# Stage 0 and stage 1's norm done by TensorE and ScalarE inside the sort

**Profile.** The page is one execution under the profiler, slowest core; times in us unless marked ns, Lnnn a source line. Parts: engine busy times, 40 slices in busy tenths (PEclk is TensorE's granted clock), DMA queues, the critical chain, the costliest instruction groups (busy, mean ns, idle before and its releaser), DMA issues.

```text
span 2888.0 us, 19046 instructions
## 1 busy us (share of the span) xinstructions
PE 1377.0 (48%) x6550; PEld 631.6 (22%) x6550; DVE 1452.8 (50%) x2087; ACT 627.2 (22%) x983; POOL 845.3 (29%) x902
## 2 busy tenths in 40 slices
PE   1022112998886000000000001088996899978889
PEld 0021112683233000000000000023454322224432
DVE  7999999536757031101110111455614655557566
ACT  1010000116510000000000000164202566640033
POOL 2000000673012787777777776300000000000000
PEclk8555555558987555555555555589997999989989
DMA  9920000000004311111111111001000000000000
GB/s 225 204 43 0 0 0 15 11 14 10 1 21 14 30 43 19 14 19 19 19 19 14 19 19 14 5 1 23 0 1 1 4 1 0 1 6 0 0 1 30
DMA packets 62550, 63.68 MB, mean 22 GB/s; under 512 B 42992, under 2 KB 57216, under 8 KB 60928
## 3 DMA queue, kind: packets, MB, share of 16 engines
q1 hardware_dynamic: 35424, 52.53, 8.8%
q0 software_dynamic: 27040, 10.02, 3.5%
HBM read 21.99 MB, written 40.50 MB: 22 GB/s over the span
## 4 chain that ended last, share of the span: by engine, by line
PE 38%; DVE 23%; POOL 23%; issue 10%; ACT 1%; POOLq 0%; DMA 0%; DVEq 0%; SPq 0%; ACTq 0%
POOL rows L1716 19%; DVE keys L1982 11%; PE bank L817 9%; PE bank L510 8%; PE bank L547 7%; PE bank L450 2%; PE bank L418 2%; POOL tok_end L1733 2%; POOL scratch_start L1708 2%; PE bank L532 2%; DVE x_pair L1327 2%; PE bank L960 1%; PE bank L969 1%; PE bank L543 1%; PE bank L979 1%
## 5 line engine op out<-in xcount | busy, mean ns | idle before, releaser
L1716 POOL DMA_INDIRECT rows<-scratch_row,idx_ring x576 | 565.1, 981 | 175.5 <-issue 175.5
L1376 PE MATMUL bank<-ident,last 128*20 128x128 f32 x3 | 0.8, 410 | 827.5 <-DVEq L1584 827.5
L740 DVE TENSOR_TENSOR hid<-hid,bank 128x512 f32<-128x512 f32 (+1 forms) x320 | 273.0, 895 | 226.7 <-PE bank L532 225.5
L1982 DVE TENSOR_TENSOR keys<-keys 128x1024 f32<-128x1024 f32 (+1 forms) x388 | 353.6, 953 | 7.5
L510 PE MATMUL bank<-wide,weights_odd 64*128 64x512 f32 x896 | 269.3, 683 | 110.6 <-ACT hid L614 109.9
L614 ACT ACTIVATE hid<-bank,weights_odd 128x512 f32<-128x512 f32 x448 | 280.9, 684 | 182.5 <-PE bank L510 180.7
L1549 DVE COPY idx_ring<-src_i 128x32 int32 (+1 forms) x18 | 3.7, 208 | 582.3 <-DMA rows<-scratch_row,idx_ring 582.1
L1860 POOL DMA_INDIRECT keys<-scratch_sorted,weights_odd x128 | 125.6, 981 | 542.5 <-DVEq L2035 499.9
L547 PE MATMUL bank<-hid,weights_odd 128*64 128x512 f32 x896 | 242.3, 621 | 0.5 <-DVE hid L740 0.5
L817 PE MATMUL bank<-wide,weights_even 128*128 128x512 f32 x416 | 185.5, 601 | 1.5 <-issue 1.5
L1376 PEld LDWEIGHTS bank<-ident,last 128*20 128x20 f32 x3 | 0.3, 114 | 828.0 <-DVEq L1584 828.0
(11 more groups left out here) (407 smaller groups left out, 2071.0 us busy)
## 6 DMA issues: line engine op xcount, KB each, us to landing
scratch_sums<-wide SPq DMA_DIRECT2D x12, 2048.0 KB, 72.6
rows<-scratch_row,idx_ring POOLq DMA_INDIRECT x576, 2.4
scratch_sums<-sums SPq DMA_DIRECT2D x18, 384.0 KB, 2.6
scratch_start<-wide SPq DMA_DIRECT2D x2, 2048.0 KB, 16.8
a_dst_e<-scratch_start SPq DMA_DIRECT2D x1, 4096.0 KB, 12.9
keys<-scratch_sorted,weights_odd POOLq DMA_INDIRECT x136, 2.3
x_pair<-in_x SPq DMA_DIRECT2D x1, 2048.0 KB, 8.0
edge_i<-in_L_ffn_edge_index SPq DMA_DIRECT2D x1, 2048.0 KB, 13.1
```

The lines of the kernel that those rows point to most:

```text
L740: v.tensor_tensor(blocks, blocks, bank[4 + b][:, :].unsqueeze(1).broadcast_to([P, KS, 512]), ALU.mult).then_inc(S("scaled"), 1)
L1716: g.indirect_dma_start(out=rows[:, b, c, :], out_offset=None, in_=row_d[:, :], in_offset=at(idx_ring[:, b, c:c + 1])).then_inc(s_gath[b], 16)
L1982: m = v.tensor_tensor(o, p, q, op)
```

**Timings so far.**

| | us |
|---|---|
| median of three runs | 2901.96 (2898.69 to 2910.04) |
| the profiled execution | 2889.67 |
| its span, first to last instruction | 2888.0 |
| the sort's steps on DVE | 31.0 to 479.3 |
| the search | 479.3 to 514.9 |
| stage 0 after the sort, with stage 1's norm | 514.9 to 660.1 |
| stage 1's network, then stage 2 | 660.1 to 809, to 898 |
| mean granted TensorE clock | 0.704 |

**Computes.**

```python
# stage 0, on p = _ln_c(x) (norm over channels), per image b
a = p @ Wa + ba;  b = p @ Wb + bb;  g = sigmoid(p @ Wg + bg)
ab = einsum('bijk,bikl->bijl', a, b)       # one 64x64 product per row i
x = x + ((g * ab) @ Wo + bo)
# stage 1, on n = _ln_t(tokens): top 2 of 8 experts by a router
logits = n @ router_w.T;  combine = top-2 softmax, renormalised
out = n;  for e: out = out + combine[:, e] * (gelu(n @ w1[e] + b1[e]) @ w2[e] + b2[e])
x = x + out
# stage 2: 3x3 block-circulant convolution of _ln_c(x), added to x
# stage 3: graph attention over edge_index (2 x 262144, plus a loop per token):
#   segment_max and segment_sum over dst, then an expert network of the scores
```

**Modification.** Stage 0 is written anew so that it fits between the sort's transposes.

- **Two images side by side.** The rows of image 0 lie on partitions 0 to 63 and those of image 1 on 64 to 127. `Wg`, `Wa`, `Wb`, `Wo` are loaded twice, once for each half. Where one matmul did one image, a pair of matmuls on different row halves and column halves of PE does both, into the two halves of one bank (`QUAD`).
- **`l0_first`** (PE) and `l0_first_scalar` (ACT) do gate, `a`, `b` and the first half of the products before k = 12, the second half behind DVE's first multiplication. Biases come from ACT, or from a matmul with one row of ones. DVE takes the reciprocal before k = 5's first step, scales during k = 6, and does the gated product in two instructions (`l0_gated`, read from four banks), before the steps (k, bit) = (11, 10) and (11, 4).
- **`sort_meanwhile_*`**: behind the fourth half of k = 12 and of k = 13 PE does `l0_rows_out` (four groups each: `x_pair` through the identity, the bias, 16 small matmuls) and ACT copies the sum to `x_pair`. Behind k = 14's halves comes the centring and squaring of stage 1's norm, before (15, 14) its reciprocal, behind k = 15's halves `ln_back`; DVE scales during k = 15.
- **Stage 1** starts with all 32 router matmuls at once, behind the search (`subs_read`).
- **`ends_vector`** moves from stage 1's group 5 to stage 2's group 4, `starts_tensor` from before stage 2 to behind PE's group 8 of it, `places_vector` from group 2 to group 9.
- POOL zeroes the image's border before the gathers, not behind them.

What waits for the gathers has thereby moved from stage 1 into stage 2. The diff, cut to its core:

```diff
-                for n in ("Wb", "Wo"):
-                    load(s, wt(s, n, [C, C]), d["L0_conv_" + n])
-                wga = wt(s, "Wga", [C, 2 * C])
-                load(s, wga[:, 0:C], d["L0_conv_Wg"])
...
+                for n in ("Wg", "Wa", "Wb", "Wo"):
+                    twice(s, wt(s, n, [P, C]), d["L0_conv_" + n])
+                for n in ("bg", "ba"):
+                    twice(s, wt(s, n, [P, 1]), d["L0_conv_" + n].rearrange("(p o) -> p o", o=1))
+                for n in ("bo", "bb"):
+                    load(s, wt(s, n, [1, C]), bcast_row(d["L0_conv_" + n], 1))
...
-            a_k = sb("a_k", [P, TOK], F32, r)
+            g_l = sb("g_l", [P, TOK // 2], F32, r)
+            a_k = sb("a_k", [P, TOK // 2], F32, r)
             b_h = sb("b_h", [P, C, C], F32, r)
-            g_l = a_k[0:C, :]
-            a_k = a_k[C:P, :]
-            b_h = b_h[C:P, :, :]
...
+            pe.wait_ge(S("chan"), at(st, "chan") + (8 if st == 1 else g + 1))
...
             pe.wait_ge(*weights_in(st))
+            if st == 1:
+                pe.wait_ge(S("subs_read"), 8)
+                for g in range(8):
+                    router_tensor(pe, 1, g)
...
-                if s == 5 * NS and meanwhile is not None:
-                    meanwhile()
...
+                if between is not None:
+                    between(g)
...
+        def ln_ahead_tensor(pe, st):
+
+            for n in range(9):
+                if n < 8:
+                    ln_centre(pe, st, n)
+                if n:
+                    ln_var(pe, st, n - 1)
...
+        def ln_ahead_recip(v, st):
+            v.wait_ge(S("std"), at(st, "std") + 8)
+            v.reciprocal(rstd0[:, :, :], rstd0[:, :, :]).then_inc(S("rstd"), 8)
...
+            pe.wait_ge(*weights_in(0))
+            pe.wait_ge(S("s0_rows"), 8)
+            for j in range(8):
+                if j >= 2:
+                    pe.wait_ge(S("s0_a"), j - 1)
+                for i, w in enumerate(("Wg", "Wa")):
+                    for b in range(B):
+                        rows, other = QUAD[b]
+                        m = nc.tensor.matmul(bank[4 + 2 * (j % 2) + i][(rows, other)[i], :], W[0, w][rows], n_pair[rows, group(j)], start=True, stop=True)
+                m.then_inc(S("s0_ga_t"), 1)
+            pe.wait_ge(S("s0_a"), 8)
+            for g in range(8):
+                if g >= 4:
+                    pe.wait_ge(S("s0_b"), g - 3)
+                nc.tensor.matmul(bank[4 + g % 4][:, :], ones_f[0:1, :], W[0, "bb"].unsqueeze(1).broadcast_to([1, 8, C]), start=True, stop=False)
+                for i in range(8):
+                    for b in range(B):
+                        rows, other = QUAD[b]
+                        m = nc.tensor.matmul(bank[4 + g % 4][other, i * C:(i + 1) * C], n_w[rows, :, 8 * g + i], W[0, "Wb"][rows], start=False, stop=(i == 7))
+                m.then_inc(S("s0_b_t"), 1)
+            ak = a_k[:, :].rearrange("k (h c) -> k h c", c=C)
+            pe.wait_ge(S("s0_b"), 8)
+            for g in range(8):
+                if g == 4:
+                    pe.wait_ge(S("s0_gab"), 1)
+                for i in range(8):
+                    for b in range(B):
+                        rows, other = QUAD[b]
+                        m = nc.tensor.matmul(bank[4 + g % 4][rows, i * C:(i + 1) * C], b_h[other, 8 * g + i, :], ak[other, :, 8 * g + i], start=True, stop=True)
+                m.then_inc(S("s0_ab_t"), 1)

...
+                src = bank[4 + g % 4].rearrange("p (t b c) -> p t b c", b=B, c=C)
                 for par in range(2):
...
-        def l0_tensor(pe):
-            pe.wait_ge(*weights_in(0))
...
-                nc.tensor.matmul(bank[4 + (j + 2) % 4][:, :], W[0, "Wga"], rows_w[:, j * 512:(j + 1) * 512], start=True, stop=True).then_inc(S("s0_ga_t"), 1)
...
-                        m = nc.tensor.matmul(bank[g % 2][C:P, i * C:(i + 1) * C], n_w[:, :, b, c0 + i], W[0, "Wb"], start=True, stop=True)
...
-                        m = nc.tensor.matmul(bank[2 + g % 2][0:C, i * C:(i + 1) * C], b_h[:, c0 + i, :], ak[:, b, :, c0 + i], start=True, stop=True)
...
+                    for b in range(B):
+                        dst = n_w[b * C:(b + 1) * C, 8 * g:8 * g + 8, :].rearrange("w (t p) c -> w p t c", p=2)[:, par, :, :]
+                        m = nc.scalar.copy(dst, src[par * C:(par + 1) * C, :, b, :])
+                m.then_inc(S("s0_rows"), 1)
...
+            for j in range(8):
+                a.wait_ge(S("s0_ga_t"), j + 1)
+                nc.scalar.activation(g_l[:, group(j)], bank[4 + 2 * (j % 2)][:, :], ACT.Sigmoid, bias=W[0, "bg"])
+                nc.scalar.activation(a_k[:, group(j)], bank[5 + 2 * (j % 2)][:, :], ACT.Identity, bias=W[0, "ba"]).then_inc(S("s0_a"), 1)
+            for g in range(8):
+                a.wait_ge(S("s0_b_t"), g + 1)
+                nc.scalar.copy(b_h[:, 8 * g:8 * g + 8, :], bank[4 + g % 4].rearrange("p (i l) -> p i l", l=C)).then_inc(S("s0_b"), 1)
+
+        def l0_gated(v, i):
+
+            v.wait_ge(S("s0_ab_t"), 4 * i + 4)
+            dst = g_l[:, :].rearrange("l (h c) -> l h c", c=C)[:, :, 32 * i:32 * i + 32]
+            v.tensor_tensor(dst, dst, psum[:, 2048:4096].rearrange("l (c j) -> l j c", j=C), ALU.mult).then_inc(S("s0_gab"), 1)
+
+        def l0_rows_out(pe, part):
+
+            if part == 0:
+                pe.wait_ge(S("s0_gab"), 2)
+            gl = g_l[:, :].rearrange("l (h c) -> l h c", c=C)
+            for n in range(4 * part, 4 * part + 4):
...
+                out_bank = bank[4 + n % 4]
+                nc.tensor.matmul(out_bank[:, :], ident[:, :], x_pair[:, group(n)], start=True, stop=False)
+                nc.tensor.matmul(out_bank[:, :], ones_f[0:1, :], W[0, "bo"].unsqueeze(1).broadcast_to([1, 8, C]), start=False, stop=False)
                 for h in range(8):
-                    m = nc.tensor.matmul(bank[n % 2][:, h * C:(h + 1) * C], gl[:, 8 * n + h, :], W[0, "Wo"], start=True, stop=True)
+                    for b in range(B):
+                        rows = QUAD[b][0]
+                        m = nc.tensor.matmul(out_bank[rows, h * C:(h + 1) * C], gl[rows, 8 * n + h, :], W[0, "Wo"][rows], start=False, stop=(h == 7))
                 m.then_inc(S("s0_out_t"), 1)

-            rows_out(0)
-            for k in range(11):
-                if k + 1 < 8:
-                    rows_out(k + 1)
-                tail_tensor(pe, 1, k)
...
-            link(v.tensor_tensor(x, x, W[0, "bo"].unsqueeze(1).broadcast_to([P, IMG, IMG]), ALU.add))
...
-                v.tensor_scalar(a_k[:, j * 512:(j + 1) * 512], bank[4 + (j + 2) % 4][C:P, :], W[0, "ba"][C:P], None, ALU.add).then_inc(S("s0_a"), 1)
...
-                    v.tensor_tensor(b_h[:, c0:c0 + 8, :], bank[g % 2][C:P, :].rearrange("p (i l) -> p i l", l=C),
...
-                    v.tensor_tensor(dst, dst, bank[2 + g % 2][0:C, :].rearrange("l (c j) -> l j c", j=C), ALU.mult).then_inc(S("s0_gab"), 1)
...
-                v.tensor_tensor(x_pair[:, group(n)], bank[n % 2][:, :], x_pair[:, group(n)], ALU.add).then_inc(S("s0_out"), 1)
...
+        def l0_rows_out_scalar(a, part):
...
+                a.wait_ge(S("s0_out_t"), n + 1)
+                nc.scalar.copy(x_pair[:, group(n)], bank[4 + n % 4][:, :]).then_inc(S("s0_out"), 1)
...
+        def sort_meanwhile_tensor(pe, k):
+
+            if k in (12, 13):
+                l0_rows_out(pe, k - 12)
+            if k == 14:
+                pe.wait_ge(S("s0_out"), 8)
+                ln_ahead_tensor(pe, 1)
+            if k == 15:
+                for n in range(8):
+                    ln_back(pe, 1, n)
+
...
+        def sort_meanwhile_vector(v, k, bit, h):
+
+            if (k, bit) == (5, 4):
+                ln_ahead_recip(v, 0)
+            if k == 6 and bit in (5, 2):
+                for n in range(4):
+                    ln_scale(v, 0, n + 4 * (bit == 2))
+            if k == 11 and bit in (10, 4):
+                l0_gated(v, int(bit == 4))
+            if (k, bit, h) == (15, 14, 0):
+                ln_ahead_recip(v, 1)
+            if k == 15 and bit in (6, 3):
+                for n in range(4):
+                    ln_scale(v, 1, n + 4 * (bit == 3))
+                if bit == 3:
+                    v.sem_inc(done(0)[0], 1)
...
-            pe.wait_ge(S("y_ready"), at(1, "y_ready") + 8)
...
-            g.memset(chan_mem[C:P, :], 0.0).then_inc(S("sort_fill"), 1)
+            g.memset(chan_mem[:, TOK // 2:TOK], 0.0).then_inc(S("sort_fill"), 1)
...
+            g.wait_ge(*done(0))
+            g.wait_ge(S("sort_zeroed"), ZEROED)
+            image_zero(g, 2)
...
             g.wait_ge(S("block_found"), 1)
...
             for n in range(NB):
                 g.indirect_dma_start(out=blocks[:, n, :], out_offset=None, in_=sorted_d[:, :], in_offset=at(found_i[:, n:n + 1])).then_inc(S("block_in"), 16)
-            g.wait_ge(*done(0))
-            image_zero(g, 2)
             g.wait_ge(S("list_at"), 1)
...
                     n += 1
+                    if n % 4 == 0:
```

(33 more changed lines are left out.)

126 lines of the change are left out of this document (35 added, 91 removed).

**Outcome.** The edit saved 4.5% of the run time.

The changed kernel takes 2772.31 us (median of four runs, 2771.39 to 2775.11), 0.9548 of the kernel before (2903.60, the median of the four runs beside it), 95% interval 0.9528 to 0.9569; the prediction was 2786, with 2757 to 2832 as its range. Its profiled execution took 2771.39, its span is 2769.6, the mean granted clock 0.718. Against the profiled execution of before that is -118.3, where the steps of the prediction added up to -116.3.

A forecast was written before the change was run, and what follows sets the result against it. No engine bounds the whole span: DVE bounds the sort, a chain on PE's side the stretch after the search. -145.2 + 16.0 + 8.5 - 7.6 + 12 = -116.3 from 2889.7 gives 2773.4, plus 12.3: 2786 us, range 2757 to 2832.

The forecast's parts named there:

- own case: The prediction's main case for the whole kernel: 2772 to 2799 us, chance 0.72.
- A: The stretch between the search and stage 1's network, 514.94 to 660.11 us, is removed: -145.2 us.
- B: Work added to DVE in the sort (gated product twice, second reciprocal, eight more scales): +16.0 us.
- C: Work added to PE and ACT in the sort: all hidden, DVE does not wait for it, 0 us.
- R1: Rival: matmul pairs in the sort run one behind the other; about 2832 or 2807 us; chance 0.12 in both forms.
- small form: R1 with only the small matmuls in the sort one behind the other: about 2807 us; chance within R1's 0.12.
- full form: R1 with all pairs in the sort one behind the other: +46, about 2832 us; chance within R1's 0.12.
- D: All 32 routers stand uncovered between search and stage 1's `up`: +8.5 us (4 to 13).
- E: `ends_vector` leaves stage 1: -7.6 us.
- F: `ends_vector` in stage 2 waits 8.2 us for the last gather, counts for 9.2: +12 us (4 to 16).
- R2: Rival: DVE's stage 1 multiplications slow the gathers, the last lands 15 us later: about 2801 us; chance 0.10.
- R3: Rival: holes at one gather in four, last gather 120 us later, stage 2 waits: about 2905 to 2910; chance 0.02.

**Why the prediction was right.**

Its time was 13.7 too long, inside the range and at the very foot of its own case (2772 to 2799); of that 2.0 are the steps' and 11.4 the offset, as the last point shows. The mechanism was right, but that the steps agree to 2.0 is luck in part: they were off by -2.2, +2.3, -1.4 and -3.0, and another +2.2 came behind stage 2, where nothing was changed. Step by step, as shifts on DVE's timeline:

- **A and B**, -129.2 forecast: -131.4 (660.11 to 528.75). The sort itself starts 1.6 earlier (28.64 against 30.28), which was not foreseen and not followed up. From there to the end of the search DVE takes 15.5 longer, forecast 16.0. The run with the reciprocals on ACT shows that this term is on the path: 13.1 off DVE, 11.6 off the end.
- **C**, 0 forecast: 0. The first deadline had 25.8 to spare, where I had nine. The step that I mis-sized is gate and `a`: 31.5 forecast, 11.9 measured (97.65 to 109.5), for two reasons: all four quadrants worked at once where I had counted two (four times the 3.69 of the first eight would be 14.8), and the clock rose behind the first eight. The windows (six of 23.14, the one shown and five more) had 4.3 and 7.2 left and not two, since the granted clock rose within them, and that was luck: at 0.50 two groups took 11.66 and not 10.5, so four would have taken 23.3, all that there was between 214.68 and 238.01. The run with the pairs undone, whose first window stayed at 0.50, shows that without the overlap of the small matmuls it is missed by 5.5, and only that.
- **R1** is out: the rule of the Trainium skill ("TensorEngine Tiling (Array Packing)", Gotcha 1: PSUM Pressure) against two row tiles in one bank did not hold these pairs up; 16 small matmuls took 2.04 side by side in one bank and 3.43 one behind the other. Its small form was also priced too high: 21 (by its own terms 22, since the deadline is missed by 12) against a measured 5.5, for it took gate and `a` at 31.5, and the clock rose in the second window. The price of its full form, 46, rests on gate and `a` one behind the other, which no run shows.
- **D**, +8.5 forecast: +10.8 (-131.4 to -120.5). The routers took 13.81, all at 0.50 clock, so the dear end of 9.8 to 14.5 applied; the row behind the cheap end, eight in 2.44, was at a mean of 0.80.
- **E**, -7.6 forecast: -9.0 (stage 2's first addition 681.27 against 810.82, less what D left).
- **F**, +12 forecast: +9.0 at the end of stage 2 (its last reciprocals but two at 766.76 against 887.28). The mechanism was as told: a wait, a count of 9.2, three groups of cover. The wait was 3.20 and not 8.2. The last gather landed at 696.1, not at 702.2: the search ended 2.2 before the forecast, and the gathers' first one, which took 4.59 us in the kernel before, took 1.12. The runs with `ends_vector` back and with the routers in the sort show that the gathers set this end, the one with pieces that most of what count and places cost was their length in one piece.
- **R2 and R3**: the gathers came 1.29 apart in the mean, with one hole of 3.27; beside the gates some took 1.09 + 0.30, beside stage 1's multiplications 1.25 in the median and 1.26 to 1.27 in the mean. The run with `ends_vector` back, where DVE stood still for 68 us, ended them 1.9 earlier. So neither cost the 15, let alone the 120. The hole is the same in all eleven traces, before the 114th gather, 3.1 to 5.0 us, whether DVE works or stands: it belongs to the gathers' own order and does not multiply as R3 feared. Its cause is open.
- **The offset.** This is the largest miss. I put the median 12.3 above the profiled execution, as it was before. After, both are the same to one us. The profiled execution of before (2889.67) lay below all the runs beside it. The trace of the kernel before that is 20.8 longer has 5.3 of them in stage 0's tail, which the change removes, 7.1 in stage 1 and 6.3 in stage 3, all at a lower granted clock, the last two in stretches that the change keeps. So how much of the offset the change took away and how much was the one short trace stays open.

**What to carry to other kernels.**

Work of one engine that fits in another's waits is free only as long as the bound engine gets nothing of it: count first what it gets, since that comes out one for one. When a stretch goes, ask which transfer was hidden behind it; here the gathers became the next limit, and of a further 10 us taken elsewhere 6 went into the wait for them. A long piece of work among short ones costs what exceeds the neighbour's lead, and most of the cost went when it was cut into pieces. An agreement of two traces to a few us shows little where stretches that nobody changed vary by more.

**What the runs showed of the hardware.**

- Gate and `a` are four matmuls of 64x64 weights and 512 columns on the four combinations of row and column halves. Two such sets, eight matmuls, took 3.69 us at a granted clock of 0.50, where one matmul of 512 columns takes 1.71 in the earlier trace rows: all four quadrants ran at once. At a clock of 1.00 eight took 2.24.
- The bias matmul, one row of ones against 512 columns, took 2.07 at a clock of 0.50, as much as the one through the 128-row identity, 2.07.
- Of the same instructions in two runs of one kernel, some ran at 0.50 and some at 0.93 granted clock, with PE busy for all of the window in both: the clock at the start of stage 1 is not the same in each run, and is worth about 5 us there.
- The products of 64x64 show no gain from the clock: the first 64 took 7.37 at a mean of 0.73, the second 7.32 at 0.59, while eight pairs of `rows_out` took 1.97 at 0.50 and 1.15 at 1.00. Why was not tried.
